# Attention and shared-expert stages: weight pieces ordered by use, head outputs kept transposed, norm inverted by ln, exp and a Newton step

**Profile.** The page is one execution under the profiler, slowest core; times in us unless marked ns, Lnnn a source line. Parts: engine busy times, 40 slices in busy tenths (PEclk is TensorE's granted clock), DMA queues, the critical chain, the costliest instruction groups (busy, mean ns, idle before and its releaser), DMA issues. The chain is left out here.

```text
span 2457.4 us, 34829 instructions
## 1 busy us (share of the span) xinstructions
PE 2017.6 (82%) x12066; PEld 1804.4 (73%) x12066; DVE 1258.1 (51%) x2845; ACT 984.9 (40%) x1847; POOL 385.0 (16%) x454
## 2 busy tenths in 40 slices
PE   4554599439995999999999999275999999869966
PEld 3443599326775989989889898175999999758855
DVE  4554355368863555455455565233666666422333
ACT  4543466135453443333333333021666666421110
POOL 0224333222200001011010010101212121101230
PEclk9777799769997999999999999587999999979988
DMA  4443366545534212221220310234667776453361
GB/s 148 128 129 89 108 185 181 146 139 159 180 127 150 102 72 55 68 73 33 86 71 32 79 50 21 80 119 147 212 227 247 229 245 231 145 163 95 107 166 59
DMA packets 153526, 312.27 MB, mean 127 GB/s; under 512 B 36806, under 2 KB 51302, under 8 KB 153392
## 3 DMA queue, kind: packets, MB, share of 16 engines
q1 hardware_dynamic: 108312, 223.87, 27.8%
q0 software_dynamic: 35040, 59.24, 9.5%
q10 hardware_dynamic: 10040, 27.39, 3.5%
HBM read 210.63 MB, written 99.62 MB: 126 GB/s over the span
## 5 line engine op out<-in xcount | busy, mean ns | idle before, releaser
L77 PE MATMUL ex_gu<-ex_x_hi,ex_w_hi 128*128 128x256 f32 x744 | 211.0, 284 | 3.8 <-issue 3.8
L79 PE MATMUL ex_gu<-ex_x_hi,ex_w_lo 128*128 128x256 f32 x744 | 211.1, 284 | 0.0
L78 PE MATMUL ex_gu<-ex_x_lo,ex_w_hi 128*128 128x256 f32 x744 | 210.3, 283 | 0.0
L1683 ACT ACTIVATE q_ex<-q_qp,q_minus 128x376 f32<-128x376 f32 x128 | 73.3, 573 | 336.9 <-PE q_qp L79 336.9
L1756 DVE SCALAR_TENSOR_TENSOR q_sq<-q_qp,q_more,q_ex 128x376 f32<-128x376 f32 x128 | 77.8, 608 | 248.9 <-ACT q_ex L1686 248.2
L77 PE MATMUL q_qp<-q_x_hi,q_wq_hi 128*128 128x376 f32 x512 | 172.2, 336 | 23.2 <-DVE q_wq_lo L1749 23.2
L78 PE MATMUL q_qp<-q_x_lo,q_wq_hi 128*128 128x376 f32 x512 | 172.1, 336 | 0.0
L79 PE MATMUL q_qp<-q_x_hi,q_wq_lo 128*128 128x376 f32 x512 | 171.9, 336 | 0.0
L77 PE MATMUL q_wp<-q_wo_hi,q_a_hi 128*125 128x512 f32 x384 | 164.3, 428 | 0.0
L78 PE MATMUL q_wp<-q_wo_lo,q_a_hi 128*125 128x512 f32 x384 | 153.9, 401 | 0.0
L79 PE MATMUL q_wp<-q_wo_hi,q_a_lo 128*125 128x512 f32 x384 | 153.3, 399 | 0.0
(11 more groups left out here) (402 smaller groups left out, 5919.4 us busy)
## 6 DMA issues: line engine op xcount, KB each, us to landing
ex_w_raw<-ffn_w SPq DMA_DIRECT2D x31, 1408.0 KB
ex_w_raw<-ffn_w SPq DMA_DIRECT2D x31, 512.0 KB
y<-ex_y ACTq DMA_DIRECT2D x31, 512.0 KB
tok_y<-te_y SPq DMA_DIRECT2D x27, 512.0 KB
tr_xn<-x SPq DMA_DIRECT2D x8, 937.5 KB
tok_xn<-tr_xn SPq DMA_DIRECT2D x8, 937.5 KB
xT_hi<-kv_x_hi SPq DMA_DIRECT2D x8, 752.0 KB, 6.1
xT_lo<-kv_x_lo SPq DMA_DIRECT2D x8, 752.0 KB, 12.7
```

What stands on the lines that cost most here:

```text
L77: eng.matmul(out, w_hi, x_hi, start=first, stop=False)
L78: eng.matmul(out, w_hi, x_lo, start=False, stop=False)
L79: return eng.matmul(out, w_lo, x_hi, start=False, stop=last)
L1683: a.activation(ex[:, z, :], qp[:, z, 0:BN], ACT.Relu, bias=minus[:, h:h + 1], scale=-1.0).then_inc(neg_done, 1)
```

**Old kernel.**

| | before |
|---|---|
| median of three runs | 2455.43 us (2455.29 to 2455.66) |
| profiled execution: its own time, span | 2459.07 us, 2457.4 us |
| PE, DVE, ACT busy | 82%, 51%, 40% |
| attention stage, first to last query matmul | 774.1 to 1520 us |
| `fa`: first gate/up matmul, last one | 1604.9, 1680 us |
| `fb`: first gate/up matmul, last one | 2160.9, 2438 us |
| `fb`: last store issued | 2448.3 us |

**Reference program.**

```python
# attention (h is normalised; k, v of 4 heads serve 16 query heads)
sq = elu(h @ Wq.T + bq) + 1                    # per head 375 x 128
qkv  = einsum('bhsd,bhde->bhse', sq, kv)       # kv = sum over tokens of sk^T v, made earlier
norm = einsum('bhsd,bhd->bhs', sq, k_sum)
attn = qkv / (norm[..., None] + 1e-6)
out  = h0 + concat_heads(attn) @ Wo.T
# feed-forward: routed experts (2 of 8) plus a shared expert, hidden size 704
sh  = silu(xf @ shw_gate) * (xf @ shw_up) @ shw_down
out = out + routed + sigmoid(xf @ shgate_w)[:, None] * sh
```

**Change tried.** Attention stage: the weight pieces come in the order in which heads use them, one piece for two heads, from arrays that the host lays out contiguously; one piece instead of four is split ahead of the loop. The activations of sequence 0 are issued after the first piece. The attention product is made with the head dimension on the partitions (six matmuls of 376 columns: three for the values, three with a broadcast column for the norm), so the three transposes per head go. The norm is inverted for all 128 partitions by ACT (ln, exp of the negative) and one Newton step on DVE, which leaves the sign reversed; `finish` subtracts in place of adding.

Shared stages: the first weights are laid out by chunk and loaded chunk by chunk, between them the second weights, which ACT's queue issued before. All `base` tiles have buffers of their own. `combine` runs in chunks 1 to 3 of a sequence, ahead of `keep`; `keep` runs in the first chunk of the next sequence and is followed by a store for each tile of 125 rows. The activations of the sequence after the next are loaded ahead of the stores.

```diff
 # attend_phase
-    START = [("q", 0, k) for k in range(KT)]
-    LATER = [("o", 0), ("o", 1), ("q", 1, 0), ...
+    NPIECE = NH // 2
+    PIECES = [("q", 0), ("q", 1), ("o", 0)] + [(kind, c + lag) for c in range(1, NPIECE) for kind, lag in (("q", 1), ("o", 0))
+                                               if c + lag < NPIECE]
+    START = 1
...
-                if i == 3:
+                if i == 1:
                     load_x(0)
...
             def attend(n):
...
                 if n:
+                    pe.wait_ge(nrm_done, n)
                     pe.wait_ge(at_done, n)
-                for i in range(BT):
-                    tk = slice(i * TP, (i + 1) * TP)
-                    mm = three(pe, op[0:TP, 0, i * VW:(i + 1) * VW], q_hi[:, z, tk], q_lo[:, z, tk],
-                               kv_hi[:, b % 2, g, :], kv_lo[:, b % 2, g, :], True, True)
-                mm.then_inc(o_full, 1)
-
-            def turn(n):
...
+                three(pe, op[:, 1, 0:BN], kv_hi[:, b % 2, g, HD:HD + 1].broadcast_to((P, P)),
+                      kv_lo[:, b % 2, g, HD:HD + 1].broadcast_to((P, P)), q_hi[:, z, :], q_lo[:, z, :], True, True)
+                three(pe, op[:, 0, 0:BN], kv_hi[:, b % 2, g, 0:HD], kv_lo[:, b % 2, g, 0:HD], q_hi[:, z, :],
+                      q_lo[:, z, :], True, True).then_inc(o_full, 1)
...
+            def norms(n):
+                act.wait_ge(o_full, n + 1)
+                if n:
+                    act.wait_ge(at_done, n)
+                a.activation(nrm[:], op[:, 1, 0:BN], ACT.Ln, bias=tiny[:, 0:1]).then_inc(ln_done, 1)
+                act.wait_ge(ln_done, n + 1)
+                a.activation(nrm[:], nrm[:], ACT.Exp, scale=-1.0).then_inc(nrm_done, 1)
...
             def split_a(n):
-                act.wait_ge(at_full, n + 1)
+                act.wait_ge(at_done, n + 1)
...
                 a.activation(rs[:], ve[:], ACT.Sqrt).then_inc(sqrt_done, 1)
+                a.preload_act_table_set("natural_log_exp_and_others")
...
                 if n < NHEADS:
                     power(n)
+                if 1 <= n <= NHEADS:
+                    norms(n - 1)
                 if n < NHEADS:
                     split_q(n)
...
-                if 2 <= n < NHEADS + 2:
-                    split_a(n - 2)
+                if 1 <= n <= NHEADS:
+                    split_a(n - 1)
...
+            def refine(n):
+
+                dve.wait_ge(nrm_done, n + 1)
+                link(v.scalar_tensor_tensor(out=off[:], in0=op[:, 1, 0:BN], scalar=1e-6, in1=nrm[:], op0=ALU.add,
+                                            op1=ALU.mult))
+                v.scalar_tensor_tensor(out=nrm[:], in0=off[:], scalar=2.0, in1=nrm[:], op0=ALU.subtract,
+                                       op1=ALU.mult).then_inc(rec_done, 1)
+
             def weigh(n):
-                dve.wait_ge(o_full, n + 1)
...
+                dve.wait_ge(rec_done, n + 1)
+                if n:
+                    dve.wait_ge(alo_done, n)
+                v.tensor_tensor(at[:], op[:, 0, 0:BN], nrm[:], ALU.mult).then_inc(at_done, 1)
...
                 if n < NHEADS:
                     features(n)
+                if 1 <= n <= NHEADS:
+                    refine(n - 1)
+                    weigh(n - 1)
                 if n < NHEADS:
                     split_q(n)
-                if 1 <= n <= NHEADS:
-                    weigh(n - 1)
...
 # shared_phase
+            load_w1(0)
+            load_x(0)
+            load_w1(1)
+            load_w2(0)
+            load_w1(2)
+            load_w2(1)
+            load_base(0)
+            for c in range(3, CH):
+                load_w1(c)
+                load_w2(c - 1)
+            load_w2(CH - 1)
             load_x(1)
...
             for m in range(1, NS + 1):
                 if m + 1 < NS:
                     load_x(m + 1)
-                for o in ended(m - 1):
+                    for o in DONE[m + 1]:
+                        load_base(o)
+                for o in DONE[m - 1]:
                     store(o)
...
-                if m and c == 1:
+                if m and c == 0:
                     keep(m - 1)
-                if join and m and c >= 3:
-                    for o in ended(m - 1)[c - 3:c - 2]:
-                        combine(o)
+                if join and 1 <= c <= BT:
+                    tiles_now = [(o, t) for o in DONE[m] for t in range(BT)]
+                    for o, t in tiles_now[(c - 1) * len(DONE[m]):c * len(DONE[m])]:
+                        combine(o, t)
...
             keep(NS - 1)
-            if join:
-                combine(len(ORDER) - 1)
```

More of the change, by code:

```diff
@@ L1347, in attend_phase @@
     PIECE, RING = 1024, 3
-    QH, OH = PIECE // HD, PIECE // D
-    START = [("q", 0, k) for k in range(KT)]
-    LATER = [("o", 0), ("o", 1), ("q", 1, 0), ("q", 1, 1), ("o", 2), ("q", 1, 2), ("q", 1, 3)] + \
-        [("o", i) for i in range(3, NH // OH)]
-    PIECES = START + LATER
+    QW = 2 * HD
+    NPIECE = NH // 2
+    PIECES = [("q", 0), ("q", 1), ("o", 0)] + [(kind, c + lag) for c in range(1, NPIECE) for kind, lag in (("q", 1), ("o", 0))
+                                               if c + lag < NPIECE]
+    START = 1
     NHEADS = B * NH
@@ L1369, in attend_phase @@
         res = room[0:TP].rearrange("p a (t d) -> p a t d", d=D)
-        wq_hi = sb("wq_hi", [P, KT, NH * HD], F32R)
-        wq_lo = sb("wq_lo", [P, KT, NH * HD], F32R)
+        wq_hi = sb("wq_hi", [P, NPIECE, KT, QW], F32R)
+        wq_lo = sb("wq_lo", [P, NPIECE, KT, QW], F32R)
         wo_hi = sb("wo_hi", [P, NH, D], F32R)
@@ L1376, in attend_phase @@
         more = sb("more", [P, NH])
+        tiny = sb("tiny", [P, 1])
         x_hi = sb("x_hi", [P, 2, KT, BN], F32R)
@@ L1384, in attend_phase @@
         q_lo = sb("q_lo", [P, 2, BN], F32R)
-        rn = sb("rn", [TP, BT, 1])
-        at = sb("at", [TP, 2, BT, HD])
+        nrm = sb("nrm", [P, BN])
+        off = sb("off", [P, BN])
+        at = sb("at", [P, BN])
         a_hi = sb("a_hi", [P, 2, BN], F32R)
@@ L1441, in attend_phase @@
         o_full = sem("o_full")
+        ln_done = sem("ln_done")
+        nrm_done = sem("nrm_done")
+        rec_done = sem("rec_done")
         at_done = sem("at_done")
-        at_full = sem("at_full")
         ahi_done = sem("ahi_done")
@@ L1475, in ended @@
             return s if (n - j) % NH == 0 and 0 <= s < B else None
-        wo_v = wo.rearrange("(h p) n -> p h n", p=P)
         def piece(i):
-            kind, c, *k = PIECES[i]
+            kind, c = PIECES[i]
+            at = slice(c * PIECE, (c + 1) * PIECE)
             if kind == "q":
[L1483 to L1487, removed]
+                return wq[:, at], raw[:, i % RING, :], wq_hi[:, c].rearrange("p k n -> p (k n)"), \
+                    wq_lo[:, c].rearrange("p k n -> p (k n)")
+            return wo[:, at], raw[:, i % RING, :], wo_hi[:, 2 * c:2 * c + 2, :].rearrange("p h n -> p (h n)"), \
+                wo_lo[:, 2 * c:2 * c + 2, :].rearrange("p h n -> p (h n)")
         block = ctx.enter_context(nc.Block())
@@ L1529, in _ @@
                 sp.dma_start(piece(i)[1], piece(i)[0]).then_inc(w_in[i % RING], 16)
+            sp.dma_start(ident[:], ident_dram[0:TP, 0:TP]).then_inc(route_in, 16)
+            sp.dma_start(upper[:], upper_dram[0:TP, 0:TP]).then_inc(route_in, 16)
             load_x(1)
@@ L1581, in queries @@
                     pe.wait_ge(sq_done, n - 1)
-                if b == 0 and h % QH == 0:
-                    pe.wait_ge(wlo_done, PIECES.index(("q", h // QH, KT - 1)) + 1)
-                hd = slice(h * HD, (h + 1) * HD)
+                if b == 0 and h % 2 == 0:
+                    pe.wait_ge(wlo_done, PIECES.index(("q", h // 2)) + 1)
+                hd = slice(h % 2 * HD, (h % 2 + 1) * HD)
                 for k in range(KT):
-                    mm = three(pe, qp[:, z, 0:BN], wq_hi[:, k, hd], wq_lo[:, k, hd], x_hi[:, b % 2, k, :],
+                    mm = three(pe, qp[:, z, 0:BN], wq_hi[:, h // 2, k, hd], wq_lo[:, h // 2, k, hd], x_hi[:, b % 2, k, :],
                                x_lo[:, b % 2, k, :], k == 0, k == KT - 1)
@@ L1611, in project @@
                 pe.wait_ge(alo_done, n + 1)
-                if b == 0 and h % OH == 0:
-                    pe.wait_ge(wlo_done, PIECES.index(("o", h // OH)) + 1)
+                if b == 0 and h % 2 == 0:
+                    pe.wait_ge(wlo_done, PIECES.index(("o", h // 2)) + 1)
                 if h == 0 and b:
@@ L1624, in transposes @@
                     if s == 0:
+                        pe.wait_ge(route_in, 32)
                         pe.wait_ge(rlo_done, 1)
@@ L1647, in ranks @@
                           stop=True).then_inc(rank_full, 1)
-            pe.wait_ge(tables, 10)
-            pe.wait_ge(route_in, 32)
+            pe.wait_ge(tables, 11)
             for n in range(STEPS):
@@ L1655, in _ @@
                     attend(n - 1)
-                if 2 <= n < NHEADS + 2:
-                    turn(n - 2)
                 for k in range(KT):
@@ L1694, in split_a @@
```

(182 more changed lines are left out.)

25 lines of the change are left out of this document (5 added, 20 removed).

**Predicted.** PE was taken as the limit in fb, though it waits 74 us, and as almost saturated in attention. Gains of about 53 us in fb, 4 in fa and 3 in attention sum to 60 us: 2396 us, range 2366 to 2428.

**Outcome.** New time over old: 0.9681, so faster.

The changed kernel takes 2378.33 us (median of four runs, 2372.3 to 2380.04) against 2455.55 us before; the ratio is 0.9681 (95% interval 0.9664 to 0.9698), about 78 us less. Its profiled execution took 2378.05 us, with a span of 2376.4 us, 81.0 us less than before.

| stretch, us | before | after | difference |
|---|---|---|---|
| start to first query matmul | 774.1 | 766.9 | -7.2 |
| first to last query product | 746.1 | 747.8 | +1.7 |
| to first gate/up matmul of `fa` | 84.7 | 79.0 | -5.7 |
| `fa`, first to last gate/up matmul | 75.0 | 70.0 | -5.0 |
| routed experts, to first matmul of `fb` | 481.0 | 471.2 | -9.8 |

What follows compares the result with a forecast made beforehand.

Steps and rivals of the forecast that it cites:

- Activations queued behind a store, 17.4 us: In fb: the 17.4 us wait for a load queued behind a store goes entirely, as the load now goes ahead.
- Keep one chunk earlier, 16.5 us: In fb: the 16.5 us wait for keep goes, since keep now runs one chunk earlier.
- About 13 us of the first weights' wait goes: Before fb's down product, 17.6 us, mostly one 12.4 us weight wait: loading by chunk takes about 13 us away.
- The start itself: Start of fb: of a 22.5 us wait for activations, 5 us goes; the rest largely remains.
- Gathers that come late may cost some 5 us: In fb, sequences 3 and 4: gathers that come late may cost some 5 us.
- The end, 7 us: End of fb: smaller stores behind keep, in place of a whole sequence stored after the last combine, save about 7 us.
- `fa`, 4 us: Start of fa: perhaps 4 us gained.
- Attention stage, about 3 us gained: Attention: PE saves some 27 us over 128 heads, added DVE work takes 30 back, the earlier start gives 6.
- The other side: ACT and DVE set every step, 2475 us: Attention: the serial ACT and DVE chain, not PE, sets every step, costing 77 us; 2475 us; slower given 0.04.

**Why the prediction held in its range, and was wrong in two terms.**

The main cause is that TensorE's waits in `fb`, the last stage, went: with the attention stage changed alone the kernel was only 4 us faster (ratio 0.9984), of 78. Three separate waits make up most of it. Running keep one chunk earlier, put alone into the kernel before, gave 19 us. Eight base buffers alone, so that loads of base no longer hold up the queue with the next activations, gave 11 us, and both 32 us. Bunching the combine of three sequences and putting it late again, in the changed kernel, cost 23 us. The remaining 20 us or so stand in the two traces only and were not isolated: the last stage's first matmul comes 21.4 in place of 31.0 us after the last gate/up matmul of the routed experts, the end 5.1 us sooner, and `fa` follows the attention stage 5.7 us earlier.

The prediction named 2396 us; 2378 lies in its range, 18 us below. That it came so near is in part luck, for its two largest misses go opposite ways: 13 us that did not come, and a loss of 5 us forecast where there was a gain. Step by step:

- *Activations queued behind a store, 17.4 us: all goes.* It went. With eight base buffers alone 3.2 us of it stayed and `fb` was 14.2 us shorter in the trace; the median of the runs fell by 11 us.
- *Keep one chunk earlier, 16.5 us.* Right. The edit alone gave 19 us: of the 16.5 us one wait of 4.7 us stayed, and the same wait in `fa` (3.1 us) went too. The rest of the 19 us is not in the list of waits; `fb` was 18.0 us shorter in the trace.
- *About 13 us of the first weights' wait goes.* This step failed: the wait was 12.4 us and is 13.1 us. ACT and DVE work through fixed lists, and the split of a later weight piece stands ahead of the low part of the hidden products that TensorE needs. The fourth piece is waited for 29.8 us, from its issue at 2132.6 to its split at 2162.4 us; activations, second weights, a load of base and eight gathers were issued just before and after it. A new order of loads moved this wait, it did not remove it. The start itself gave 9.7 us in place of 5.
- *Gathers that come late may cost some 5 us.* The sign was wrong, and this is the larger miss: the kernel before already paid for late gathers, and bunched and late again they cost the changed kernel 23 us. In the kernel before, with three sequences combined in chunks 3 to 5, DVE waited 12.1 us for rows, and TensorE behind it waited and then ran at the lower clock: 0.54 on average from 2340 to 2350 us. Of this, the list of TensorE's waits showed 5 us. Spread over the sequences and moved into chunks 1 to 3, the same gathers cost DVE 2.5 us and TensorE nothing between the first and the last keep.
- *The end, 7 us.* It gave 5.1 us.
- *`fa`, 4 us.* It gave more: 5.0 us inside it, of which keep made 3.1 us, and a start 5.7 us earlier.
- *Attention stage, about 3 us gained: 27 saved, 30 given back, 6 from the start.* The sum was right (4 us measured), and so in the main was the mechanism. TensorE saves 0.28 us in a plain step (5.44 to 5.16 us), more than the 0.2 forecast, and gives it back in the steps where a sequence ends: the one with the root of the variance takes 9.52 in place of 7.08 us. The steps in which TensorE works for the router, which the prediction also named, keep the gain (6.14 us from 1277.82 us on, before 6.42 us from 1282.26 us on). With the Newton step left out, two DVE operations of 0.55 us per head, the kernel was 36 us faster still. These operations stand in DVE's list ahead of the queries' low part, as the changed kernel's DVE timeline shows:

```profile
1278.98 0.61 DVE L1761 SCALAR_TENSOR_TENSOR q_sq<-q_qp,q_more,q_ex 128x376 f32<-128x376 f32 x1 [2.05 <-ACT q_ex L1679]
1280.00 0.55 DVE L1772 SCALAR_TENSOR_TENSOR q_off<-q_op,q_nrm 128x376 f32<-128x376 f32 x1 [0.41 <-ACT q_nrm L1687]
1280.59 0.55 DVE L1774 SCALAR_TENSOR_TENSOR q_nrm<-q_off,q_nrm 128x376 f32<-128x376 f32 x1
...
1281.63 0.54 DVE L1766 TENSOR_TENSOR q_q_lo<-q_sq,q_q_hi 128x376 fp32r<-128x376 f32 x1
```

- *The other side: ACT and DVE set every step, 2475 us.* They do not: in plain steps TensorE sets the 5.16 us, and without the Newton step these take as long (5.18 us). The chain shows mainly once a sequence, when the statistics lengthen DVE's list and ACT reloads its tables. ACT, then TensorE, in the changed kernel:

```profile
1258.60 0.20 ACT L1703 ACTIVATE q_rs<-q_ve 125x3 f32<-125x3 f32 x1 [1.96 <-DVE q_ve L1803]
1258.82 1.28 ACT L1704 ACT_TABLE_LOAD   x1
1260.12 0.57 ACT L1676 ACTIVATE q_ex<-q_qp,q_minus 128x376 f32<-128x376 f32 x1
```

```profile
1264.51 0.49 PE L77 MATMUL q_op<-q_q_hi,q_kv_hi 128*128 128x376 f32 x1 [2.55 <-DVE q_q_lo L1766]
```

With root and inverse both made by ln and exp, so that no table is loaded in the loop, this wait fell to 1.4 us and the kernel by 16 us. The loads are not new: the kernel before makes two a sequence as well, and there the longest such wait was 1.4 us; the long wait takes both, the loads and the longer list. The Trainium skill (ScalarE: Activation LUTs, Table sets: the hidden batching unit) states that ln followed by exp needs one load of a set that holds both; the trace of the changed kernel agrees, with no load in plain steps and two of 1.28 us around each sqrt.

**What to carry to other kernels.**

Where an engine works through a fixed list, as in this kernel, an operation that waits for a transfer belongs early in the slack, and spread out, not just ahead of what the bottleneck needs next; look for its price in the distance between equal marks of successive rounds, since the list of waits shows only a part. Taking work off a saturated engine brings little if the helpers' longer list no longer fits the longest step, even where it fits the plain one: here 0.28 us a head was saved and given back. A queue that issues in order should not hold the next input behind a load that must first see a slow store.

**What the runs showed of the hardware that was not expected.**

A short wait cost more than itself. After the wait of 2.55 us TensorE's granted clock fell to the lower of its two levels, 1.2 GHz. Windows of the changed kernel (window, length, busy us of PE, PEld, DVE, ACT and POOL, granted clock, share and rate of DMA):

```profile
1266.00:1268.00 2.00, 2.00 (x6) 1.69 (x6) 0.44 (x2) 1.36 (x3) 0.00 (x0) 0.50 0.62 88
1268.00:1270.00 2.00, 2.00 (x11) 1.71 (x10) 1.88 (x4) 0.62 (x2) 0.00 (x0) 0.96 0.39 160
```

Right after the wait a matmul of 376 columns started every 0.31 us in place of 0.17, and in the window at 0.50 one of 512 columns every 0.43 us in place of 0.23. The Trainium skill (TensorE: Matmul & The Clock Gate, Part 1) names two states of this clock, 1.2 and 2.4 GHz; by that a window between them, as 0.96, is a mean over both, and the rows here lie between 0.50 and 1.00. How long a wait must be is not settled here: in the kernel before a wait of 1.42 us was followed by 0.62 and 0.52 in the next two windows of 2 us, while without the Newton step waits of up to 1.4 us left the mean of the stage at 1.00.
